# Router, norm and token-block work at other places, a second token-block buffer, and GpSimd subtractions in four pieces

**Profile.** The page is one execution under the profiler, slowest core; times in us unless marked ns, Lnnn a source line. Parts: engine busy times, 40 slices in busy tenths (PEclk is TensorE's granted clock), DMA queues, the critical chain, the costliest instruction groups (busy, mean ns, idle before and its releaser), DMA issues.

```text
span 1011.7 us, 14762 instructions
## 1 busy us (share of the span) xinstructions
PE 940.4 (93%) x4896; PEld 721.8 (71%) x4896; DVE 662.2 (65%) x1084; ACT 344.1 (34%) x637; POOL 470.0 (46%) x374
## 2 busy tenths in 40 slices
PE   4779999999999898859999999989899999999988
PEld 3557766676676665448888888868678888888867
DVE  7678777788677764464556656566866565566566
ACT  5165555557455554311122212133421111222111
POOL 4212101301201366536678666664386666786630
PEclk9789997999898975989999999989999999999989
DMA  7763352435234210202121111111121121211102
GB/s 280 168 147 95 76 114 56 94 84 93 64 85 105 42 23 2 85 20 62 43 62 62 41 62 41 51 52 42 72 79 60 42 62 41 62 61 43 41 1 83
DMA packets 42346, 70.83 MB, mean 70 GB/s; under 512 B 5312, under 2 KB 21184, under 8 KB 42048
## 3 DMA queue, kind: packets, MB, share of 16 engines
q1 hardware_dynamic: 42304, 70.29, 26.0%
HBM read 55.33 MB, written 14.68 MB: 69 GB/s over the span
## 4 chain that ended last, share of the span: by engine, by line
PE 67%; issue 17%; DVE 6%; POOL 5%; DMA 3%; ACT 2%; SPq 1%; POOLq 0%; DVEq 0%; ACTq 0%
PE bank L1223 20%; PE bank L1224 19%; PE bank L1225 19%; PE bank L1298 3%; PE bank L1288 2%; PE bank L1278 2%; PE bank L1228 1%; POOL xa L454 1%; DMA q_st<-q_scr 1%; POOL x_l L505 1%; POOL cx_l L423 1%; DMA q_scr<-qx_l 1%; DVE comb L1111 1%; PE bank L1543 1%; DMA wfc_raw<-wfc 1%
## 5 line engine op out<-in xcount | busy, mean ns | idle before, releaser
L1223 PE MATMUL bank<-x_l,w_h 128*128 128x512 f32 x504 | 200.8, 398 | 20.9 <-POOL w_l L534 10.4
L867 DVE TENSOR_REDUCE mcol<-bank 128x2 f32<-128x512 f32 x256 | 171.2, 681 | 73.6 <-PE bank L1278 72.5
L720 ACT ACTIVATE probs<-bank 128x512 f32<-128x512 f32 x256 | 150.6, 595 | 148.9 <-PE bank L1288 148.2
L1224 PE MATMUL bank<-x_h,w_l 128*128 128x512 f32 x504 | 198.9, 395 | 0.0
L1225 PE MATMUL bank<-x_h,w_h 128*128 128x512 f32 x504 | 198.6, 394 | 0.0
L577 ACT ACTIVATE hT_h<-bank 128x512 fp32r<-128x512 f32 x72 | 43.2, 599 | 364.9 <-DVE bank L1157 356.4
L1071 DVE SCALAR_TENSOR_TENSOR xa<-bank,tgf,xa 128x512 f32<-128x512 f32 x128 | 96.1, 751 | 81.9 <-PE bank L1225 81.9
L534 POOL TENSOR_TENSOR w_l<-raw,w_h 128x1792 fp32r<-128x1792 f32 (+2 forms) x39 | 146.5, 3759 | 2.9
L1278 PEld LDWEIGHTS bank<-k_st,q_st 65*128 65x128 f32 x512 | 100.0, 215 | 47.8 <-issue 14.5
L1278 PE MATMUL bank<-k_st,q_st 65*128 65x256 f32 x512 | 120.5, 326 | 13.8 <-DMA q_st<-q_scr 9.5
L1223 PEld LDWEIGHTS bank<-x_l,w_h 128*128 128x128 f32 x504 | 96.2, 191 | 45.9 <-POOL w_l L534 10.9
(11 more groups left out here) (134 smaller groups left out, 1397.8 us busy)
## 6 DMA issues: line engine op xcount, KB each, us to landing
raw<-w_gu SPq DMA_DIRECT2D x36, 512.0 KB, 3.3
q_st<-q_scr SPq DMA_DIRECT2D x96, 128.0 KB, 3.8
dnraw<-w_dn SPq DMA_DIRECT2D x36, 256.0 KB, 2.7
xa<-x SPq DMA_DIRECT2D x4, 1024.0 KB, 7.4
cx_raw<-ctxT SPq DMA_DIRECT2D x16, 256.0 KB, 3.5
q_scr<-qx_h SPq DMA_DIRECT2D x16, 256.0 KB, 2.1
q_scr<-qx_l SPq DMA_DIRECT2D x16, 256.0 KB, 2.1
out<-xa SPq DMA_DIRECT2D x16, 256.0 KB, 2.0
```

The lines of the kernel that those rows point to most:

```text
L720: nc.scalar.activation(probs[:, p, 2 * (u % 2):2 * (u % 2) + 2, :], STB[u % 2][:, :].rearrange("p (r q) -> p r q", r=2), ACT.Exp, scale=fl ...
L867: v.tensor_reduce(mcol[:, par, at:at + 2], bank[u % sm_banks(n)][:, :].rearrange("p (r k) -> p r k", r=2), AX.X, ALU.max).then_inc(max_ok, 1)
L1223: mm(out, a_h, b_l, start=start, stop=False, skip_group_check=onto)
L1224: mm(out, a_l, b_h, start=False, stop=False, skip_group_check=onto)
```

**Old kernel.**

| what | number |
|---|---|
| median of three runs | 1004.12 us |
| the profiled execution, its own time | 1013.46 us |
| its span in the trace | 1011.7 us |
| PE busy | 940.4 us (93%) |
| VectorE (DVE) busy | 662.2 us (65%) |
| GpSimd (POOL) busy | 470.0 us (46%) |
| ScalarE (ACT) busy | 344.1 us (34%) |
| 360 to 385 us: PE busy, granted clock | 21.18 of 25 us, 0.77 |
| 440 to 460 us: PE busy, granted clock | 9.55 of 20 us, 0.74 |
| 460 to 700 us: PE busy, granted clock | 235.22 of 240 us, 0.99 |
| 740 to 980 us: PE busy, granted clock | 234.61 of 240 us, 0.98 |

**Computes.**

```python
# x: (8, 256, 512), ctx: (8, 256, 512); 32 heads of 16, 8 key groups
x = x + tanh(g_xattn[0]) * attention(layernorm(x), ctx, ctx, Wq, Wk, Wv, Wfc, bfc)

def ffn(h):                                   # h = layernorm(x), 2048 tokens x 512
    logits = h @ router_weight.T              # 2048 x 8
    topk_vals, topk_idx = top_k(logits, 2)
    comb_w = sum(softmax(topk_vals) * (topk_idx < 8), -1)
    shared = (silu(h @ sh_gate.T) * (h @ sh_up.T)) @ sh_down.T    # inner width 2048
    routed = (silu(h @ r_gate.T) * (h @ r_up.T)) @ r_down.T       # inner width 256
    return shared + routed * comb_w[:, None]

x = x + tanh(g_ffn[0]) * ffn(layernorm(x))
```

**Change tried.** Token blocks: blocks 1 and 3 of the first half are staged in two unused slots of `xn` instead of `xs0`; `x2_copy` then waits for the split of the block two before it, not one, and the normalised tiles alternate between two slots of `xn`. GpSimd's subtractions for `w_l` are issued in four pieces for every block, not for the first alone. GpSimd's `roots2(1, ...)` stands behind `split_gu(2)` and `block_sums(3)` in the first pair. The attention's last output projection (`f_part`) stands behind `product(7)` in the first quad. `top_two` reads PSUM where it read a copy, and one addition in `weights` is a reduction; `weights` of each half stands between the accumulations of tile 3 and 4 in the last pair, not ahead of the pair. `down_last` begins with tiles 4 and 5, and two of its waits are for smaller counts.

```diff
@@ -139,7 +139,7 @@
         logT = sb("logT", [P, BLOCK])
-        strips = sb("strips", [P, 4, TILES, EXPERTS])
+        strips = sb("strips", [P, TILES, EXPERTS])
         lg = sb("lg", [P, 3, TILES, EXPERTS])
@@ -220,6 +220,13 @@
             return xs1[:, j - 1, :, :] if half and j else xs0[:, :, :]
+
+        def staged(j):
+
+            return xn[:, 2:4, :].rearrange("p a (b k) -> p (a b) k", k=SLOT) if j % 2 else xs0[:, 0:4, :]
+
+        def xn_slot(half, k):
+            return xn[:, k % 4 if half else k % 2, :]
@@ -479,14 +486,16 @@
-                at = xs0
+                at, b = xs0, staged(k)
                 pool.wait_ge(x2_cp, 2 * k + 2)
-                g.tensor_tensor(at[:, 1 + T1, :], at[:, 0, :], at[:, 1 + B11, :], ALU.subtract).then_inc(t_ok, 1)
-                g.tensor_tensor(at[:, 1 + T3, :], at[:, 1 + B22, :], at[:, 0, :], ALU.subtract).then_inc(t_ok, 1)
+                if k > 0:
+                    pool.wait_ge(x7_ok, k)
+                g.tensor_tensor(at[:, 1 + T1, :], b[:, 0, :], b[:, 1 + B11, :], ALU.subtract).then_inc(t_ok, 1)
+                g.tensor_tensor(at[:, 1 + T3, :], b[:, 1 + B22, :], b[:, 0, :], ALU.subtract).then_inc(t_ok, 1)
                 pool.wait_ge(t_ok, 4 * k + 1)
-                g.tensor_tensor(at[:, 1 + T2, :], at[:, 1 + B22, :], at[:, 1 + T1, :], ALU.subtract).then_inc(t_ok, 1)
+                g.tensor_tensor(at[:, 1 + T2, :], b[:, 1 + B22, :], at[:, 1 + T1, :], ALU.subtract).then_inc(t_ok, 1)
                 pool.wait_ge(t_ok, 4 * k + 3)
-                g.tensor_tensor(at[:, 1 + T4, :], at[:, 1 + B21, :], at[:, 1 + T2, :], ALU.subtract).then_inc(t_ok, 1)
+                g.tensor_tensor(at[:, 1 + T4, :], b[:, 1 + B21, :], at[:, 1 + T2, :], ALU.subtract).then_inc(t_ok, 1)
@@ -495,15 +504,17 @@
                 sl = slice(j * P, (j + 1) * P)
-                xs_v = xs0[:, 1:8, :].rearrange("p a (c q) -> p (a c) q", c=2)
-                hi = x7_h[:, :, :, :].rearrange("p a c q -> p (a c) q")[:, :, sl]
-                lo = x7_l[:, :, :, :].rearrange("p a c q -> p (a c) q")[:, :, sl]
+                blocks_v = staged(j)[:, 1:4, :].rearrange("p a (c q) -> p a c q", c=2)
+                sums_v = xs0[:, 4:8, :].rearrange("p a (c q) -> p a c q", c=2)
+                hi, lo = x7_h[:, :, :, sl], x7_l[:, :, :, sl]
                 pool.wait_ge(t_ok, 4 * j + 4)
-                g.tensor_copy(hi, xs_v).then_inc(x7_hi, 1)
+                g.tensor_copy(hi[:, 0:3], blocks_v)
+                g.tensor_copy(hi[:, 3:7], sums_v).then_inc(x7_hi, 1)
                 pool.wait_ge(x7_hi, j + 1)
-                for part in (slice(0, 4), slice(4, 8), slice(8, 11), slice(11, 14)):
-                    last = g.tensor_tensor(lo[:, part, :], xs_v[:, part, :], hi[:, part, :].bitcast(f32), ALU.subtract)
-                last.then_inc(x7_ok, 1)
+                g.tensor_tensor(lo[:, 0:2], blocks_v[:, 0:2], hi[:, 0:2].bitcast(f32), ALU.subtract)
+                g.tensor_tensor(lo[:, 2:3], blocks_v[:, 2:3], hi[:, 2:3].bitcast(f32), ALU.subtract)
+                g.tensor_tensor(lo[:, 3:5], sums_v[:, 0:2], hi[:, 3:5].bitcast(f32), ALU.subtract)
+                g.tensor_tensor(lo[:, 5:7], sums_v[:, 2:4], hi[:, 5:7].bitcast(f32), ALU.subtract).then_inc(x7_ok, 1)
@@ -530,7 +541,7 @@
                 pool.wait_ge(gu_hi, G + 1)
-                for part in (slice(0, 2), slice(2, 4), slice(4, 6), slice(6, 7)) if is_at(G, 0) else (slice(0, 7),):
+                for part in (slice(0, 2), slice(2, 4), slice(4, 6), slice(6, 7)):
                     last = g.tensor_tensor(w_l[f][:, part, :], raw[f][:, part, :], w_h[f][:, part, :].bitcast(f32),
@@ -560,11 +571,11 @@
                     split_dn(2 * M + f, f, M)
-                if half == 0 and is_at(m, 0):
-                    roots2(1, HTILES, 2 * HTILES)
                 if not at_end:
...
                     block_sums(2 * M + 3, 1, True)
+                if half == 0 and is_at(m, 0):
+                    roots2(1, HTILES, 2 * HTILES)
                 if half == 0 and is_at(m, PAIRS - 1):
@@ -694,17 +705,19 @@
                     act.wait_ge(x_tr, T // P)
-                if half or k >= 4:
-                    act.wait_ge(x2_tr, HTILES * half + k - 3)
-                normalise(1, tile_at(half, k), xn[:, k % 4, :]).then_inc(xn2_ok, 1)
+                if half:
+                    act.wait_ge(x2_tr, HTILES + k - 3)
+                elif k >= 2:
+                    act.wait_ge(x2_tr, k - 1)
+                if half and k == 0:
+                    act.wait_ge(x7_ok, TILES)
+                normalise(1, tile_at(half, k), xn_slot(half, k)).then_inc(xn2_ok, 1)
...
                 act.wait_ge(x2_tr, HTILES * half + k + 1)
-                if half == 0 and k >= 2:
-                    act.wait_ge(x7_ok, k // 2)
-                if half == 1 and k < 2:
-                    act.wait_ge(x7_ok, TILES)
-                to = slot_of(half, k // 2)
+                if half == 0 and k >= 4:
+                    act.wait_ge(x7_ok, k // 2 - 1)
+                to = slot_of(half, k // 2) if half else staged(k // 2)
                 lot = to[:, 0:2, :] if k % 2 else to[:, 1 + B11:2 + B21, :]
@@ -1091,13 +1104,13 @@
                 dve.wait_ge(lg_tr, half + 1)
-                v.tensor_copy(strips[:, :, :, :], bank[5][:, :].rearrange("p (j b e) -> p b j e", j=TILES, b=4)
-                              [:, :, :, 0:EXPERTS]).then_inc(lg_ok, 1)
+                parts = bank[5][:, :].rearrange("p (j b e) -> p b j e", j=TILES, b=4)[:, :, :, 0:EXPERTS]
+                v.tensor_copy(strips[:, :, :], parts[:, 0, :, :]).then_inc(lg_ok, 1)
                 dve.wait_ge(lg_ok, 4 * half + 1)
-                v.tensor_tensor(lg[:, 0, :, :], strips[:, 0, :, :], strips[:, 1, :, :], ALU.add).then_inc(lg_ok, 1)
-                v.tensor_tensor(lg[:, 2, :, :], strips[:, 0, :, :], strips[:, 2, :, :], ALU.add).then_inc(lg_ok, 1)
+                v.tensor_tensor(lg[:, 0, :, :], parts[:, 1, :, :], strips[:, :, :], ALU.add).then_inc(lg_ok, 1)
+                v.tensor_tensor(lg[:, 2, :, :], parts[:, 2, :, :], strips[:, :, :], ALU.add).then_inc(lg_ok, 1)
                 dve.wait_ge(lg_ok, 4 * half + 3)
-                v.tensor_tensor(lg[:, 1, :, :], lg[:, 2, :, :], strips[:, 3, :, :], ALU.add).then_inc(lg_ok, 1)
+                v.tensor_tensor(lg[:, 1, :, :], parts[:, 3, :, :], lg[:, 2, :, :], ALU.add).then_inc(lg_ok, 1)
                 dve.wait_ge(lg_ok, 4 * half + 4)
@@ -1111,7 +1124,7 @@
                 dve.wait_ge(comb_ok, 5 * half + 3)
-                v.tensor_tensor(comb[:, 4, :], comb[:, 2, :], comb[:, 3, :], ALU.add).then_inc(comb_ok, 1)
+                v.tensor_reduce(comb[:, 4, :], comb[:, 2:4, :].rearrange("p a j -> p j a"), AX.X, ALU.add).then_inc(comb_ok, 1)
                 dve.wait_ge(comb_ok, 5 * half + 4)
@@ -1127,19 +1140,21 @@
                     h_low(G - 1, 1 - f, 1)
-                if opening and f == 0:
-                    f_sum(BLOCKS - 1, 1, 0)
-                    f_sum(BLOCKS - 1, 1, 1)
                 if after_turn:
...
                 add(u3[:, :], bank[1], r1).then_inc(u3_ok, 1)
+                if opening and f == 0:
+                    f_sum(BLOCKS - 1, 1, 0)
+                    f_sum(BLOCKS - 1, 1, 1)
                 if after_turn:
...
                         accumulate(half, M - 1, j, Y[j % 4], False)
+                        if j == 3 and is_at(m, PAIRS - 1):
+                            weights(half)
                 if is_at(m, 0):
@@ -1185,8 +1200,6 @@
                 M = PAIRS * half + m
-                if is_at(m, PAIRS - 1):
-                    weights(half)
                 quad(half, m, 0)
@@ -1203,7 +1216,7 @@
                                 x7_rest_low(i, c)
-                            if i == 2:
+                            if i == 1:
                                 for j in (4, 5):
@@ -1306,7 +1319,7 @@
                 for c in range(DC):
-                    last = tr(to[:, c * P:(c + 1) * P], xn[:, k % 4, :][:, c * P:(c + 1) * P])
+                    last = tr(to[:, c * P:(c + 1) * P], xn_slot(half, k)[:, c * P:(c + 1) * P])
                 last.then_inc(x2_tr, 1)
@@ -1501,7 +1514,7 @@
                     if j == 1:
-                        pe.wait_ge(lg_ok, 4 * half + 1)
+                        pe.wait_ge(lg_ok, 4 * half + 4)
                     down_bank(M, j)
@@ -1511,22 +1524,26 @@
                 pe.wait_ge(h_lo[1], 2 * M + 1)
+                pe.wait_ge(u3_ok, 2 * M + 2)
+                pe.wait_ge(s0_ok, 2 * M + 2)
                 if half == 0:
-                    pe.wait_ge(x2_cp, T // P)
-                    pe.wait_ge(t_ok, 8 * TILES)
-                for j in range(4):
-                    down_bank(M, j)
+                    pe.wait_ge(x2_cp, T // P - 2)
+                    pe.wait_ge(t_ok, 8 * TILES - 4)
+                for j in (4, 5, 0, 1, 2, 3):
+                    if j == 2 and half == 0:
+                        pe.wait_ge(x2_cp, T // P)
```

(13 more changed lines are left out.)

**Outcome.** New time over old: 0.9503, so faster.

The kernel after takes 957.49 us (median of four runs, 951.29 to 962.23); the kernel before took 1005.81 us over the runs beside it. The ratio is 0.9503, with a 95% interval of 0.9454 to 0.9551. The prediction was 983 us with a range of 976 to 991: the direction was right, and the gain of 48.3 us is more than twice the forecast 21 us.

A forecast was written before the change was run, and what follows sets the result against it. The prediction took TensorE to bound the feed-forward, leaving only single waits at the seams to remove. Gains of 7 + 7 + 3 + 4 + 1.5 + 3 = 25.5 us, less 4.5 us for new waits, made 983 us, range 976 to 991.

The forecast's parts named there:

- 4 us for the token blocks: Token blocks: a second buffer removes 7.6 us of TensorE waits, but ScalarE and VectorE softmax work limits it: 4 us gained.
- The 10.4 us wait for the weights' low part: TensorE's wait for w_l: split ahead of the norm root removes 10.4 us, 3 us new wait for u2: 7 us gained.
- The router's weights: Two waits for u, 7.3 us, hidden between two accumulations: 7 us gained, plus 3 us for half clock behind them.
- The last projection: TensorE's 2.3 us wait before the attention's last projection: only the shorter GpSimd pieces help, 1.5 us gained.
- the waits for xs and c: TensorE's waits for xs and c, 2.6 and 2.1 us: 3 us gained together.
- The steady pairs: Feed-forward's steady pairs: TensorE bounds them, so nothing gained, and longer GpSimd work in four pieces costs nothing.
- The 4.5 us taken back for new waits: New waits in the reordered queues: 4.5 us subtracted from the summed gains of 25.5 us.

**Why the prediction was wrong.**

**The main cause of the outcome.** The kernel after is faster by 48 us, and the largest part, 19.8 of the 51.3 us between the two traces, comes from one relaxed wait in the attention's last block: ScalarE's copy of a token block waited until GpSimd had split the block before it, and with a second buffer it doesn't. Putting that wait back, with the buffer kept, took the time from 957.5 to 979.3 us; giving the kernel before the second buffer alone took it from 1006.0 to 985.8 us.

**The step that failed: 4 us for the token blocks.** The prediction took the 7.6 us of TensorE's waits for the copies of the token blocks as the whole price and cut it to 4 us, because the softmax work of ScalarE and VectorE was said to limit the stretch too. The stretch gave 19.8 us. Both halves were wrong. The softmax work didn't limit it: without the wait TensorE was busy for 47.22 of the 50 us from 335 to 385 us. And the price was more than the stops: with the wait put back and 14 spare matmuls ahead of each of the three places where TensorE waits for a block, the time fell from 979.3 to 967.8 us, and the granted clock, 0.50 to 0.73 for long parts of the stretch without them, was 1.00 throughout. The stretch took 35.6 us without the wait, 46.4 us with the wait and the spare matmuls, and 55.6 us with the wait alone. So of 20 us, 10.8 us are the slower pace of the chain (ScalarE's copy, then GpSimd's differences and split, then the next copy) and 9.2 us matmuls at half clock. The row to see it in stood in the table of the profile: a clock of 0.77 from 360 to 385 us. The prediction charged half clock for the two waits behind the router's weights alone, and none here, where the two stops of 3.03 and 3.81 us were followed by 12 and 19 us at half clock.

The Trainium skill, in "TensorE: Matmul & The Clock Gate", section "What's actually happening", says that the array's clock is gated, that the default is the throttled state, and that recent activity releases it. By that rule spare work in the stops should hold the clock up, and the trace agrees, with 1.00 for 0.50. It doesn't agree everywhere: with the wait put back and no spare work, PE was busy for 15.74 of the 16 us from 378 to 394 us and the clock stayed at 0.50.

**The other waits: the same step failed, on a smaller scale.** Behind each wait that the prediction priced without half clock, the trace of the kernel before shows some. Every slow matmul starts 0.43 us after the one before it instead of 0.23 us, so it loses 0.2 us. The estimates below add this loss to the stops, and come close to the measured gains.

**The 10.4 us wait for the weights' low part: right, in part by luck.** It was forecast that 7 us are gained and that VectorE's wait for the later norm root brings a new wait of 3 us. The stretch gave 6.5 us, and the new wait is 2.98 us. Half clock was left out on both sides: 9 slow matmuls behind the old stop, 14 behind the new one. The two nearly cancel (10.4 + 1.8 - 3.0 - 2.8 = 6.4 us, an estimate).

**The router's weights: right in kind, too small.** 7 us for the waits for `u` and 3 us for the clock were forecast; the two last pairs gave 7.1 and 6.3 us. The prediction counted nine slow matmuls behind each wait, as behind the 10.4 us stop; the trace of the kernel before has 14 behind each of these two (7.3 + 2 x 2.8 = 12.9 us, an estimate). The change has two remedies for this, the later place among the accumulations and GpSimd's subtraction in four pieces, and the prediction credited the place. Undoing the place alone cost 3.8 us, the pieces alone 4.1 us (at another spot, the attention's end), both 12.3 us. At the last pairs themselves that is 3.1, 0.0 and 10.4 us. With both undone VectorE's operation on a tile of 128x8 takes 3.95 us and ends within 0.03 us of GpSimd's subtraction of 4.01 us that began 0.09 us before it; in four pieces it takes 1.22 us. Either remedy takes most of the wait away. The 3.0 us between 10.4 and 13.4 us were not tried apart; with both undone the stops are 3.40 and 3.25 us with about 8 slow matmuls behind each, and before they were 4.08 and 3.25 us with 14.

The Trainium skill, in "SBUF — State Buffer", section "Who interferes with whom", says that the one port pair that VectorE and GpSimd share is held exclusively. By that rule an operation that needs this pair and comes second is held for the whole instruction beside it, and the trace agrees, 3.95 us beside 4.01 us.

**The last projection, and the waits for xs and c: too small.** 1.5 us was forecast for the attention's end, from the shorter GpSimd pieces, and 3.2 us came, with a remaining wait of 1.1 us for ScalarE's `r`. The gain hangs on the pieces: with GpSimd's subtraction in one instruction again, all else as after, this stretch took 38.2 us, as before (38.3 us), for 35.1 us. Whether the projection's new place adds to it wasn't tried. The size missed the half clock behind the old 2.3 us wait (granted 0.50 from 422 to 424 us). For the turn between the halves (`xs`, a token block of the second half) and the router's top two (`c`) 3 us was forecast and 5.9 us came. Behind each of these two waits the kernel before ran at half clock for some 3 us (granted 0.50 from 713 to 715 us and from 750 to 752 us), a loss of about 1.7 us each: 2.6 + 2.1 + 3.4 us, less new waits of 1.4 and 0.7 us, is 6.0 us, an estimate. These are read from the two traces only; the order in `down_last` and the top two that reads PSUM weren't tried apart.

**The steady pairs: right.** 188.96 us before and after in each half, with GpSimd's work in four pieces.

**The 4.5 us taken back for new waits: counted twice.** Beside the forecast 3 us wait for `u2`, which has its own term, the new waits after are 1.4 us for an accumulation, 0.7 us for `u` and 1.1 us for `r`. So 3.2 us did come, but the gains measured stretch by stretch are net of them, and nothing is left to take back.

The sizes, forecast and measured: token blocks 4 and 19.8 us, router's weights 10 and 13.4, xs and c 3 and 5.9, attention's end 1.5 and 3.2, the weights' low part 7 and 6.5, and 4.5 taken back for nothing. The first of them is most of the miss.

**What to carry to other kernels.**

Price a stop of TensorE at the stop plus the half-clock stretch behind it, and read that stretch at its place, from the granted clock in short windows: in this kernel it was 3 to 6 us in the dense products and up to 19 us in the attention, where PE showed as busy nearly all through. Where two engines hand a buffer to and fro once per step, the wait to look for is the copy that waits for the buffer's last reader; its pace shows in the distance from step to step, not in the sum of waits. If a tiny VectorE operation takes as long as the GpSimd instruction beside it, shorten that instruction or move the operation: at the last pairs either alone took away most of the loss (7.3 and 10.4 of 10.4 us).

**What the runs showed of the hardware that was not expected.**

- After a stop of 3.81 us in the attention TensorE stayed at half clock for 19 us; in the same stretch of the kernel with the wait put back it did so while busy for 15.74 of 16 us. What makes it last was not tried.
- In the feed-forward the length of the half clock did not follow the length of the stop. Behind 10.45 us there were 9 slow matmuls of 512 columns (4 us), behind 4.08 and 3.25 us 14 each (6 us). The same stop of 2.96 to 2.99 us at the first pair's seam, which six of the kernels have, was followed by 7, 7, 9, 9, 14 and 14 (3.1 to 6.1 us), which goes with the scatter of that seam. Stops of 2.15, 2.25 and 2.57 us were also followed by some 3 us of half clock.
- The start of the kernel, some three quarters of its attention, took 332.9 to 344.9 us over eight traces in which that part is almost the same program, with half-clock stretches at varying places; behind it the unchanged pairs of the feed-forward repeat to 0.1 us. The scatter between runs of one kernel, 3.3 to 13.8 us, may lie there; that was not tried.
- VectorE's additions of PSUM and SBUF (128x512) took 0.68 to 0.70 us beside GpSimd's long subtraction as well; the operations that lasted as long as GpSimd's had all their operands in SBUF (3.95 us for 128x8).
